# Counting TensorE's semaphore waits up through a two-step loop body and taking each semaphore down once at its end

## The chip, the cores and the metric

The kernel runs on one core of one Trainium2 chip. The metric is the device time of one execution in microseconds (us). Engines are named as the profile names them: PE is TensorE's matmuls, PEld its weight loads, DVE VectorE, ACT ScalarE, POOL GpSimd, SP SyncE. A "q" behind an engine's name (PEq, PEldq) means its sequencer: instructions that only wait, count or branch.

## What is computed

One transformer block on x of shape (4, 2048, 256): a modulated layer norm, attention with 16 heads of width 16 and a bias that depends on the distance of query and key, a gated residual, a second modulated layer norm, and a feed-forward part whose operands are rounded to a 4-bit format in blocks of 16. Cut to the attention, which the change touches:

```python
h = _layernorm(x) * (1 + ca) + sa
k, v, q = split(einsum('bld,ed->ble', h, w_in))           # 16 heads of width 16
logits = einsum('bhld,bhmd->bhlm', q, k) / sqrt(16) + bias # 2048 x 2048 for each of 4 x 16
attn = softmax(logits, axis=-1)
out = einsum('bhlm,bhmd->bhld', attn, v)
x = x + ga * out
```

## The kernel before

It is written out by hand, engine by engine: each engine has its own instruction stream, and semaphores tie the streams together. Four blocks follow each other: set-up, projections (q, k and v go to scratch in HBM), the attention, and the feed-forward part. No scheduler moves anything; the order on an engine is that of the code.

The attention takes 256 steps (16 heads x 4 batches x 4 chunks of 512 queries). A step goes through 16 key tiles of 128. For each, TensorE makes the logits of 128 keys x 512 queries in a bank of `p_log`, in two calls of four small matmuls that work side by side on 32 columns each: `log_products` (q times k, L815) and `log_bias` (the bias, L824). ScalarE takes the exponential of the bank into `probs` (L969) and gives the bank back (`s_bank`); there are three banks. `values` (L834) multiplies `probs` with v into `p_acc`; its matmuls are fp32 and come as two passes. Beside that TensorE works two steps ahead on `p_max` (`max_part`, L803), whose row maxima VectorE takes (L992). Products, bias and half of the values calls use rows 64 to 127 of the array, the maxima and the other half of the values rows 0 to 63, and the two halves of the array work side by side. Once in a step TensorE turns the row maxima (`shift_rows`, L843) and the output of an earlier step (`out_rows`, L849), both in banks of `p_log`.

Two steps (p = 0 and p = 1) make the body of a loop, `pe.Fori(1, STEPS // 2 - 1)`, which runs 126 times; steps 0, 1, 254 and 255 are written out. The loop ends with register arithmetic and a branch (line L928). Only TensorE has this loop; the other engines' attention streams are written out in full.

TensorE waits in two ways. `take(token, count)` waits until a semaphore has reached a count and then lowers it by that count, so that the same constants serve in every trip of the loop:

```python
def take(token, count):
    pe.wait_ge(token, count)
    pe.sem_inc(token, -count)
```

`past(done, count)` waits on a semaphore that only ever rises, against a register that the loop counts up, and then counts a semaphore of its own (`s_pturn`, L796). A body has 76 takes and 10 pasts.
Takes are on `s_bank` (ACT gave a bank back, 32 in a body), `s_slot` (DVE gave half of `p_max` back, 14), `s_pv` (the other half of a values pair is done, 14), `s_acc` (`p_acc` is copied, L948), and on DMA landings: `s_qlog`, `s_qmax`, `s_kmax`, `s_klog`, `s_vload`. At the start of each step stand `take(s_qlog[p])` and `past(s_win[p])`: the latter waits for the bias window, a DMA that POOL issues a step earlier (L1033), and for the shift rows that POOL stores behind it.

Of the kernel before, what the change touches and what calls it, by code (L numbers as in the profile page):

```python
# [20 lines left out]
def adaln_block_kernel(nc, x_in, w_in, offs, amps, sharp, w_gate, w_up, w_down, c_in, wmod, out):  # L21
# [36 lines left out]
    with ctx:  # L58
# [100 lines left out]
        with ExitStack() as st:  # L159
# [40 lines left out]
            with ExitStack() as st1:  # L200
# [13 lines left out]
                with nc.Block() as block:  # L214
                    @block.sync
                    def _(sp):
                        with sp.Fori(0, B) as b:
                            for q in range(NC):
                                sp.dma_start(X[:, bass.ds(b * NT + q * TPC, TPC), :],
                                             x_in[bass.ds(b, 1), q * CH:(q + 1) * CH, :].rearrange(  # L220
                                                 "a (t p) d -> p (a t) d", p=P)).then_inc(s_xin, 16)
# [404 lines left out]
        with ExitStack() as st:  # L626
# [64 lines left out]
            with nc.Block() as block:  # L691
# [95 lines left out]

                @block.tensor
                def _(pe):
                    def take(token, count):  # L790
                        pe.wait_ge(token, count)
                        pe.sem_inc(token, -count)  # L792

                    def past(done, count):
                        pe.wait_ge(done, count)
                        pe.sem_inc(s_pturn, 1)  # L796

                    def max_part(x, p, part):

                        hf, at = x // TPC, x % TPC * P  # L800
                        to = hf * HW + part * CH
                        for g in range(GROUPS):
                            last = nc.tensor.matmul(p_max[g * COLS:(g + 1) * COLS, x % 2, part * CH:(part + 1) * CH],  # L803
                                                    q_max[MAX_SIDE:MAX_SIDE + STACK, p, at + g * COLS:at + (g + 1) * COLS],
                                                    k_max[MAX_SIDE:MAX_SIDE + STACK, to:to + CH],
                                                    start=True, stop=True, tile_position=(MAX_SIDE, g * COLS))
                        if part == HB - 1:
                            last.then_inc(s_mx[x % 2], 1)

                    def log_products(p, kt):  # L810

                        rows = STACK + SHIFT_ROWS
                        for g in range(GROUPS):
                            at = kt * P + g * COLS
                            nc.tensor.matmul(p_log[g * COLS:(g + 1) * COLS, bank_of(POS_LOG[kt]), :],  # L815
                                             k_log[LOG_SIDE:LOG_SIDE + rows, at:at + COLS],
                                             q_log[LOG_SIDE:LOG_SIDE + rows, p, :],
                                             start=True, stop=False, tile_position=(LOG_SIDE, g * COLS))

                    def log_bias(p, kt):  # L820

                        for g in range(GROUPS):
                            y = kt * P + g * COLS
                            last = nc.tensor.matmul(p_log[g * COLS:(g + 1) * COLS, bank_of(POS_LOG[kt]), :],  # L824
                                                    pick[LOG_SIDE:LOG_SIDE + ROWS, :],
                                                    bias_win[LOG_SIDE:LOG_SIDE + ROWS, p, y:y + CH],
                                                    start=False, stop=True, tile_position=(LOG_SIDE, g * COLS))
                        last.then_inc(s_log, 1)

                    def values(r, j):  # L830

                        for g in range(QUAD):
                            kt = j * QUAD + g
                            last = nc.tensor.matmul(p_acc[g * VW:(g + 1) * VW, :], v_st[r * ROWS:(r + 1) * ROWS, kt, :],  # L834
                                                    probs[r * ROWS:(r + 1) * ROWS, kt, :],
                                                    start=(j == 0 and r == 0), stop=(j == NQ - 1 and r == 1),
                                                    tile_position=(r * ROWS, g * VW))
                        last.then_inc(s_pvend if j == NQ - 1 and r == 1 else s_pv, 1)
# [13 lines left out]
                    def step(i, p, turn, begins=False, drains=False, more=True, follows=True):  # L852

                        take(s_qlog[p], 16 * Q_DMAS)
                        past(s_win[p], 16 * (WIN_DMAS + SHIFT_DMAS) * (turn + 1))
                        def slot(x):
                            if x == 0:
                                take(s_qmax[p], 16 * Q_DMAS)
                            if p == 0 and x % TPC == 0 and not begins:
                                take(s_kmax[x // TPC], 16 * K_DMAS)  # L860
                            if x == 1:
                                past(s_row, ready(i + LEAD - 1))
                            else:
                                take(s_slot, 1)

                        def bank(kt):
                            if POS_LOG[kt] == POS_SHIFT + BANKS:
                                if follows:
                                    past(s_shT, ready(i + 1))
                            elif POS_LOG[kt] == POS_OUT + BANKS:  # L870
                                if drains:
                                    past(s_oc, ready(i - LEAD))
                            else:
                                take(s_bank, 1)

                        for j in range(NQ):
                            first, q = j * QUAD, (j + 2) % NQ
                            has_values = j >= 2 or not begins
                            if p == 0:
                                take(s_klog[j], 16 * K_DMAS)  # L880
                            for n in range(QUAD):
                                kt, x = first + n, 2 * j + n // 3
                                item = more and n in (0, 3)
                                bank(kt)
                                log_products(p, kt)
                                if item:
                                    slot(x)
                                    max_part(x, p, 0)
                                if n == 1:
                                    if has_values:  # L890
                                        if q > 0:
                                            take(s_pv, 1)
                                        elif not begins:
                                            take(s_acc, 1)
                                        if p == (0 if q < 2 else 1):
                                            take(s_vload[q], 16 * V_DMAS)
                                        values(0, q)
                                log_bias(p, kt)
                                if item:
                                    max_part(x, p, 1)  # L900
                            if has_values:
                                take(s_pv, 1)
                                values(1, q)
                            if j == 1:
                                take(s_bank, 1)
                                if follows:
                                    shift_rows(i + 1, 1 - p, bank_of(POS_SHIFT))
                            if j == 2:
                                take(s_bank, 1)
                                if drains:  # L910
                                    out_rows(p, bank_of(POS_OUT))
# [13 lines left out]
                    pe.wait_ge(s_shT, ready(0))  # L925
                    step(0, 0, 0, begins=True)
                    step(1, 1, 0)
                    with pe.Fori(1, STEPS // 2 - 1) as t2:  # L928
                        for p in range(2):
                            step(t2 * 2 + p, p, t2, drains=True)  # L930
                    step(STEPS - 2, 0, STEPS // 2 - 1, drains=True, more=False)
                    step(STEPS - 1, 1, STEPS // 2 - 1, drains=True, more=False, follows=False)
                    take(s_bank, BANKS)
# [425 lines left out]
```

## Time and profile before

| | |
|---|---|
| median of 3 runs | 4472.08 us (4452.2 to 4480.61) |
| the profiled execution | 4481.45 us |
| its span, first to last instruction | 4479.7 us |
| mean granted TensorE clock over the span | 0.958 |
| busy: PE, DVE, ACT, POOL | 90%, 76%, 62%, 22% |
| attention, first to last turn of the shift rows | 465.1 to 3738.8 us |

The attention is three quarters of the span. The profile counts PE as busy from the start of a matmul to a modelled end, so two calls that follow each other without a break overlap by about 0.17 us, and an idle time shown for PE is that much shorter than the time in which the array took nothing in.

### The profile page before, as it was taken

How to read it: one execution, taken by the hardware profiler on the slowest of the kernel's cores; microseconds unless marked ns; L12 is line 12 of the kernel's file. 1: busy time of each engine (PE TensorE's matmuls, PEld its weight loads, DVE VectorE, ACT ScalarE, POOL GpSimd, SP SyncE). 2: the span in 40 equal slices, each digit the busy share in tenths (PEclk: the TensorE clock that was granted, in tenths of full speed). 3: DMA queues.
4: the chain of work that ended last, by engine and by line, in shares of the span. 5: the costliest groups of instructions: out<-in, count | busy, mean ns of one | idle time of the engine just before them, and what ended most of it. 6: DMA issues, size and time to landing. Idle time of an engine off the chain costs nothing. (4 is left out here: it accounts for less than half of the span.)

```text
span 4479.7 us, 174097 instructions
## 1 busy us (share of the span) xinstructions
PE 4036.1 (90%) x69912; PEld 2022.1 (45%) x69912; DVE 3424.8 (76%) x5890; ACT 2755.3 (62%) x5354; POOL 979.2 (22%) x2644
## 2 busy tenths in 40 slices
PE   2397899999999999999999999999999996788888
PEld 1164344444444444444444444444444442455555
DVE  6533777777787877777777877777777775999998
ACT  1154577777777777777777777777777774222222
POOL 0000123222222223232222222232323223000000
PEclk7598899999999999999999999999999998899999
DMA  3244122121212122222212121222222111000000
GB/s 100 61 158 153 41 51 62 46 61 44 61 45 60 47 58 54 51 58 50 60 44 62 44 61 45 59 53 54 56 50 61 45 45 51 9 13 13 13 14 14
DMA packets 391544, 238.25 MB, mean 53 GB/s; under 512 B 275426, under 2 KB 365922, under 8 KB 388962
## 3 DMA queue, kind: packets, MB, share of 16 engines
q0 software_dynamic: 146432, 116.42, 10.4%
q1 hardware_dynamic: 242418, 117.69, 9.7%
q10 hardware_dynamic: 2544, 2.76, 0.2%
q14 instruction: 130, 1.06, 0.1%
q8 instruction: 20, 0.33, 0.0%
HBM read 191.11 MB, written 44.64 MB: 53 GB/s over the span
## 5 line engine op out<-in xcount | busy, mean ns | idle before, releaser
L992 DVE CUSTOM_DVE_ANT_0 half_out<-p_max,sum_tab 128x1024 bf16<-128x1024 f32 x2048 | 2490.0, 1225 | 769.2 <-PE p_max L803 766.2
L969 ACT ACTIVATE probs<-p_log 128x512 f32<-128x512 f32 x4096 | 2223.8, 597 | 796.6 <-PE p_log L824 774.1
L834 PE MATMUL p_acc<-probs,v_st 64*32 64x512 f32 x16384 | 2178.3, 600 | 46.8 <-PEq L792 21.4
L815 PE MATMUL p_log<-q_log,k_log 50*32 50x512 f16 x16384 | 1627.8, 384 | 55.2 <-PEq L792 50.0
L824 PE MATMUL p_log<-bias_win,pick 64*32 64x512 f16 x16384 | 1629.1, 383 | 2.7 <-issue 2.7
L803 PE MATMUL p_max<-k_max,q_max 48*32 48x512 f16 x16384 | 1286.6, 385 | 43.2 <-PEq L792 34.8
L815 PEld LDWEIGHTS p_log<-q_log,k_log 50*32 50x32 f16 x16384 | 494.8, 90 | 874.1 <-issue 729.2
L834 PEld LDWEIGHTS p_acc<-probs,v_st 64*32 64x32 f32 x16384 | 441.0, 105 | 234.1 <-issue 170.7
L803 PEld LDWEIGHTS p_max<-k_max,q_max 48*32 48x32 f16 x16384 | 374.9, 89 | 215.5 <-issue 122.7
L824 PEld LDWEIGHTS p_log<-bias_win,pick 64*32 64x32 f16 x16384 | 425.7, 91 | 91.7 <-issue 23.4
L1047 POOL DMA_DIRECT2D q_log<-shiftT x256 | 163.4, 638 | 1019.5 <-ACT shiftT L960 1013.2
L1307 PE MATMUL p_gu<-wguT,qT 128*128 128x512 f32 (+1 forms) x768 | 322.7, 570 | 0.9 <-DVE src L1250 0.9
L1033 POOL DMA_DIRECT2D bias_win<-g_scr x256 | 179.1, 700 | 243.1 <-PE p_log L824 219.3
L1216 ACT COPY qT<-p_t 128x896 f32<-128x896 f32 x67 | 60.7, 906 | 268.5 <-PE p_t L1299 268.5
L1307 PEld LDWEIGHTS p_gu<-wguT,qT 128*128 128x128 f32 x768 | 142.2, 192 | 156.4 <-issue 126.0
L849 PEld LDWEIGHTS p_log<-ident,accT 128*128 128x128 f32 x1024 | 107.7, 141 | 214.3 <-issue 214.2
L1067 POOL TENSOR_TENSOR o_two<-o_raw 128x136 f32<-128x136 f32 x256 | 109.8, 429 | 398.1 <-ACT o_raw L954 397.9
L1220 ACT ACTIVATE gs<-p_gu 128x704 f32<-128x704 f32 x64 | 48.5, 757 | 239.8 <-PE p_gu L1307 239.8
L1316 PE MATMUL p_dn<-wdg,qT 128*128 (+3 forms) x768 | 191.4, 391 | 2.3 <-ACT qT L1217 2.3
L1299 PE MATMUL p_t<-ident,qd 128*128 128x128 f32 (+1 forms) x536 | 75.6, 286 | 127.9 <-DVE qd L1281 127.9
L1054 POOL TENSOR_SCALAR neg_max<-row_max 128x4 f32<-128x4 f32 x256 | 54.6, 213 | 623.3 <-DVE row_max L1001 623.3
L992 DVE DVE_READ_ACCUMULATOR2_ANT half_max<- 128x1 f32 x2048 | 171.0, 83 | 0.0
(131 smaller groups left out, 2922.5 us busy)
## 6 DMA issues: line engine op xcount, KB each, us to landing
bias_win<-g_scr POOLq DMA_DIRECT2D x256, 316.0 KB, 9.0
sum_tab<-g_sum_scr POOLq DMA_DIRECT2D x64, 496.0 KB, 4.9
q_scr<-part SPq DMA_DIRECT2D x32, 384.0 KB, 2.4
k_scr<-part SPq DMA_DIRECT2D x32, 384.0 KB, 2.7
k_max<-k_scr SPq DMA_DIRECT2D x128, 96.0 KB
q_max<-q_scr SPq DMA_DIRECT2D x256, 48.0 KB
k_log<-k_scr SPq DMA_DIRECT2D x256, 48.0 KB
q_log<-q_scr SPq DMA_DIRECT2D x256, 48.0 KB
```

What stands on the lines that cost most here:

```text
L803: last = nc.tensor.matmul(p_max[g * COLS:(g + 1) * COLS, x % 2, part * CH:(part + 1) * CH], q_max[MAX_SIDE:MAX_SIDE + STACK, p, at + g * C ...
L815: nc.tensor.matmul(p_log[g * COLS:(g + 1) * COLS, bank_of(POS_LOG[kt]), :], k_log[LOG_SIDE:LOG_SIDE + rows, at:at + COLS], q_log[LOG_SIDE: ...
L824: last = nc.tensor.matmul(p_log[g * COLS:(g + 1) * COLS, bank_of(POS_LOG[kt]), :], pick[LOG_SIDE:LOG_SIDE + ROWS, :], bias_win[LOG_SIDE:LO ...
L834: last = nc.tensor.matmul(p_acc[g * VW:(g + 1) * VW, :], v_st[r * ROWS:(r + 1) * ROWS, kt, :], probs[r * ROWS:(r + 1) * ROWS, kt, :], star ...
L849: last = nc.tensor.transpose(p_log[:, bank, t * P:(t + 1) * P], accT[:, pr, t * P:(t + 1) * P], ident[:])
L969: nc.scalar.activation(probs[:, kt, :], p_log[:, bank_of(POS_LOG[kt]), :], ACT.Exp).then_inc(s_bank, 1)
L992: nc.vector.tensor_tensor_reduce(out=half_out[:, x % 2, :], in0=p_max[:, x % 2, :], in1=sum_tab[:, h % 2, at:at + HW], scale=1.0, scalar=- ...
L1033: pool.dma_start(bias_win[LOG_SIDE:LOG_SIDE + ROWS, i % 2, :], bass.AP(g_scr, h * G2 + c * CH, [[H * G2, 2], [1, COLS], [1, WIN]])).then_i ...
L1047: pool.dma_start(q_log[at:at + SHIFT_ROWS, s % 2, :].rearrange("r (t p) -> r t p", p=P), shiftT[:, s % 2, :]).then_inc(s_win[s % 2], 16)
L1067: nc.gpsimd.tensor_tensor(o_two[:], o_raw[:, i % 2, :, 0:2, :], o_raw[:, i % 2, :, 2:4, :], ALU.add).then_inc(s_two, 1)
L1307: last = nc.tensor.matmul(p_gu[:, at:end], qT[:, 1 - u, f * P:(f + 1) * P], wguT[:, f, at:end], start=(f == 0), stop=(f == FC - 1))
L1316: last = nc.tensor.matmul(p_dn[:, 0:D], qT[0:rows, u, D + k * P:D + (k + 1) * P], gain, start=(k == 0), stop=(k == FT - 1))
```

## The change

`take` no longer lowers the semaphore. It keeps, while the program is built, how much of each semaphore has been waited for, and waits for the running sum. `settle` lowers each semaphore that was waited for by its sum. It stands after steps 0 and 1 and at the end of the loop's body.
```diff
                     def take(token, count):
-                        pe.wait_ge(token, count)
-                        pe.sem_inc(token, -count)
+                        taken[token.name] = (token, taken.get(token.name, (token, 0))[1] + count)
+                        pe.wait_ge(token, taken[token.name][1])
+
+                    def settle():
+                        for token, count in taken.values():
+                            pe.sem_inc(token, -count)
+                        taken.clear()
...
                     step(1, 1, 0)
+                    settle()
                     with pe.Fori(1, STEPS // 2 - 1) as t2:
                         for p in range(2):
                             step(t2 * 2 + p, p, t2, drains=True)
+                        settle()
```

The order of matmuls, copies and DMAs is the same on every engine. In the built program a loop body has 39 semaphore instructions: 18 that `settle` makes, one behind the other, 10 of `past`, and 11 that only wait. `settle` has 18 because that many semaphores are taken in a body: two each of `s_qlog`, `s_qmax`, `s_kmax`, four each of `s_klog`, `s_vload`, and `s_bank`, `s_slot`, `s_pv`, `s_acc`. Of the 76 waits 60 are part of a weight load, 4 of a register instruction, and 12 are in the 11 instructions that only wait (eight of those in p = 0, where a DMA's landing is waited for at the same load).

## Rows read from the trace of the kernel before

**Rows 1.** The page's busy time, share of the span and instructions of three engines.
```profile
PE 4036.1 (90%) x69912; PEld 2022.1 (45%) x69912; DVE 3424.8 (76%) x5890; ACT 2755.3 (62%) x5354; POOL 979.2 (22%) x2644
```
**Rows 2.** Waits of PE, 480 to 3730 us: us in total, times, longest us.
```profile
PE p_log L815 <- PEq L792: 45.7, 25, 5.3
PE p_acc L834 <- PEq L792: 20.5, 12, 3.6
```
**Rows 3.** Line L843, a quiet stretch: count, ns min/median/max, first and last start.
```profile
L843 PE MATMUL p_log<-ident_h,shift x11: 219/219/219, 1230.5 to 1354.7; 128*8 128x128 f16 x11
```
**Rows 4.** Line L792 over the whole span.
```profile
L792 PEldq EVENT_SEMAPHORE  x9726: 51/51/51, 425.3 to 3768.1; - x199
```
**Rows 5.** Timeline of PE around the loop's branch: start us, us, what, [idle before].
```profile
1273.31 1.04 PE L834 MATMUL p_acc<-probs,v_st 64*32 64x512 f32 x8
1274.39 0.40 PE L815 MATMUL p_log<-q_log,k_log 50*32 50x512 f16 x4
...
1274.86 0.40 PE L824 MATMUL p_log<-bias_win,pick 64*32 64x512 f16 x4
...
1275.09 0.39 PE L815 MATMUL p_log<-q_log,k_log 50*32 50x512 f16 x4
...
1275.31 0.39 PE L824 MATMUL p_log<-bias_win,pick 64*32 64x512 f16 x4
...
1275.74 0.39 PE L824 MATMUL p_log<-bias_win,pick 64*32 64x512 f16 x4
```
**Rows 6.** PE's sequencer there: the loop's arithmetic, and L792 from 1274.05 to 1274.78.
```profile
L928 PEldq ALU_OP  x1: 36/36/36, 1273.2 to 1273.2; - x1
L792 PEldq EVENT_SEMAPHORE  x5: 51/51/51, 1274.1 to 1274.7; - x5
```
**Rows 7.** Timeline: ACT gives a bank back, TensorE goes on.
```profile
1275.32 0.60 ACT L969 ACTIVATE probs<-p_log 128x512 f32<-128x512 f32 x1 [0.66 <-PE p_log L824]
...
1276.03 0.13 PEld L815 LDWEIGHTS p_log<-q_log,k_log 50*32 50x32 f16 x4 [0.40 <-issue]
```
**Rows 8.** Timeline, feed-forward part: a load that has the wait itself.
```profile
4104.58 0.88 DVE L1250 TENSOR_TENSOR src<-gs,p_gu 128x704 f32<-128x704 f32 x1
...
4105.51 0.19 PEld L1307 LDWEIGHTS p_gu<-wguT,qT 128*128 128x128 f32 x1 [0.23 <-DVE src L1250]
```
**Rows 9.** The sequencer's own instructions ahead of that load and behind it.
```profile
L1303 PEldq FUSED_REGOPS  x1: 37/37/37, 4104.6 to 4104.6; - x1
L1311 PEldq FUSED_REGOPS  x1: 37/37/37, 4105.6 to 4105.6; - x1
```
**Rows 10.** Timeline: the copy of `p_acc`, and products and bias around the values call that waits.
```profile
1255.61 0.60 ACT L948 COPY accT<-p_acc 128x512 f32<-128x512 f32 x1
...
1255.99 0.39 PE L815 MATMUL p_log<-q_log,k_log 50*32 50x512 f16 x4
...
1256.54 0.40 PE L824 MATMUL p_log<-bias_win,pick 64*32 64x512 f16 x4
```
**Rows 11.** Stretches: us, busy (instructions) of PE, PEld, DVE, ACT, POOL, PEclk, DMA.
```profile
1804.48:1823.55 19.07, 14.89 (x265) 6.42 (x262) 10.03 (x19) 9.89 (x20) 4.11 (x11) 0.82 0.39 77
2010.20:2025.61 15.41, 13.98 (x266) 6.38 (x262) 10.03 (x19) 9.72 (x20) 4.10 (x11) 0.89 0.42 85
2319.92:2333.68 13.76, 12.45 (x265) 5.81 (x261) 9.95 (x19) 9.65 (x20) 3.64 (x10) 1.00 0.26 64
...
988.00:994.00 6.00, 3.63 (x68) 1.98 (x76) 2.15 (x6) 1.96 (x5) 0.66 (x4) 0.80 0.56 89
...
3264.00:3270.00 6.00, 4.14 (x104) 2.00 (x95) 3.00 (x5) 3.15 (x6) 1.44 (x3) 1.00 0.10 16
```
**Rows 12.** Timeline of PE: three starts behind idle times.
```profile
990.31 0.40 PE L815 MATMUL p_log<-q_log,k_log 50*32 50x512 f16 x4 [2.38 <-PEq L792]
...
3266.58 0.63 PE L834 MATMUL p_acc<-probs,v_st 64*32 64x512 f32 x4 [1.86 <-PEq L792]
...
3468.95 0.63 PE L834 MATMUL p_acc<-probs,v_st 64*32 64x512 f32 x4 [2.07 <-PEq L792]
```

More of the change, by code:

```diff
@@ L789, in _ @@
                 def _(pe):
+                    taken = {}
                     def take(token, count):
-                        pe.wait_ge(token, count)
-                        pe.sem_inc(token, -count)
+                        taken[token.name] = (token, taken.get(token.name, (token, 0))[1] + count)
[4 more added lines that the diff above has]
+                        taken.clear()
                     def past(done, count):
```

## The prediction

> **What bounds the kernel now.** I read the page first: PE is busy 90% of the span, more than any other engine [rows 1]. Then, for the attention alone, PE's waits: 66 us of idle time in 3250, in 37 places, all of them at a step's start or at a load of v [rows 2]. So PE hardly ever stands still in the profile's sense, and that says little, since a busy time covers small delays between calls. The timeline shows these. Products and bias calls follow each other by 0.22 us where nothing holds them (1275.09 to 1275.31), and that is the time the rows 64 to 127 of the array need for one call [rows 5]. The quiet stretch gives the pace: ten steps in 124.2 us, 12.42 us a step, 24.84 us a body [rows 3]. Rows 64 to 127 have 32 calls of 0.215 us in a step, four values calls of two passes at 0.43 us, 10.3 us together, and with the two turns about 11. So over 1 us of a step is delay. ScalarE and VectorE wait for PE, not the reverse: ACT sat idle 0.66 us for a bias call right there [rows 7]. The kernel is bound by PE's chain, which runs through ACT's release of a bank and PE's sequencer.
>
> **What a take costs.** All takes show as L792, an instruction of 51 ns, 9726 of them recorded [rows 4]. Back to back they start 0.15 to 0.16 us apart: five from 1274.1 to 1274.7 [rows 6]. I take 0.155 us as the sequencer's price of a semaphore instruction, waiting or not.
>
> **What is removed.** Where a take really waits, its price is the path from the release to the weight load. ACT ends at 1275.32 + 0.60 = 1275.92 and the load starts at 1276.03: 0.11 us [rows 7]. Where the load has the wait itself, DVE ends at 4104.58 + 0.88 = 4105.46 and the load starts at 4105.51: 0.05 us [rows 8]. So a wait on the path gains 0.06 us once it is part of the load. It is on the path where the array has run dry. In a body I find:
> - six bank waits at the fourth key tile of a quarter, as the one at 1276.03: 6 x 0.06 = 0.36 us. ACT's copy gives the bank back about when the array is free, so the whole 0.06 counts;
> - the wait for `p_acc`, twice. In p = 0 the copy ends at 1255.61 + 0.60 = 1256.21, the bias behind the values call starts at 1256.54, and the array could have taken it at 1255.99 + 0.22 = 1256.21 [rows 10]. Two takes stand there (`s_acc`, then `s_vload`), the second long satisfied; now `s_vload` is waited for ahead of `s_acc`, so 0.15 + 0.06 = 0.21 us go; in p = 1, 0.06;
> - the wait for the first half of the same values pair (`s_pv`), twice, 0.12 us;
> - small rest, a `s_slot` take that holds a bias back: 0.05 us.
>
> Together 0.8 us a body. All other takes lie under matmuls that are still streaming, and gain nothing. The eight waits of p = 0 where a landing is waited for at the same load stay separate instructions and gain nothing.
>
> **What is added.** At the body's end 18 semaphore instructions stand one behind the other: 18 x 0.155 = 2.8 us. They begin where the loop's arithmetic now begins, 1273.2 [rows 6], perhaps 0.1 earlier. Can they run ahead, under the last values call, which ends at 1273.31 + 1.04 = 1274.35 [rows 5]? They can, by 1.1 us; but behind them still come arithmetic, branch, the register move and the wait for the window, which take from 1273.2 to 1274.39 today. That chain already ends exactly when the array gets free: it has no slack. Two of its takes (`s_qlog`, `s_klog`) go into other instructions, 0.3 us. So the first products of the next body start 0.1 earlier + 2.8 - 0.3 = 2.4 us later, at 1276.8, and PE sits idle 2.4 us in each body. Some comes back at once: the takes ahead of the first maxima hold the first bias 0.47 us behind its products (1274.39 to 1274.86) where 0.22 would do [rows 5], and they shrink to one, 0.25 us. Net at the head: +2.15 us. ACT has only three banks (3 x 0.6 us) and has emptied them before 2.4 us are over, and PE is itself the bound, so nobody makes up for it. What is queued behind the 18 on PE: everything; ACT, DVE, and POOL's window load, which follows the logits, all slide with it.
>
> Net of semaphores: 2.15 - 0.8 = +1.35 us a body, 126 bodies and one settle more: 127 x 1.35 = +171 us.
>
> **The clock.** PE now idles 0.04 us at the head; with 2.4 us per body it may lose its clock. The trace has such idle times from late DMAs. Of the idle times in the attention over 2 us, eleven, all were followed by a granted clock of 1.2 GHz for a few us; the shortest is 2.07 [rows 12], and behind the one of 2.38 us the stretch has a mean clock of 0.80 [rows 11, 12]. Of twelve between 1.0 and 1.9 us four were; the longest of them, 1.86, was not [rows 11, 12]. So I take it that 17 of 20 bodies lose it. The price: a step with an idle time of 1.29 us and a clock of 0.89 took 15.41 us, one with 1.17 us and 1.00 took 13.76, and PE was busy 13.98 against 12.45 us [rows 11]: 1.5 to 1.65, say 1.55 us. 127 x 0.85 x 1.55 = +167 us.
>
> The Trainium skill (TensorE: Matmul & The Clock Gate, "Why this matters for your kernels") warns only of idle gaps between bursts that are longer than this one. By it the clock would mostly hold, which is my second case below; the eleven idle times speak for the first.
>
> **What is given back.** Late DMAs now stall PE at the head of a body: 45.7 us in 25 waits, up to 5.3 each [rows 2]. A stall up to 2.4 us long disappears in the new one: 30 us by those 25. Ten of them cost a fall of the clock already, 10 x 1.55 = 15 us, which I have counted again. -45 us.
>
> **Sum**, against the profiled execution: 4481.5 + 171 + 167 - 45 = 4775 us. The median of the runs shown lies 9.4 us under it, so the time is **4765 us**.
>
> **Rivals.**
> - *The clock holds* (0.18). For it: four of twelve shorter idle times only. Then the clock's term is nil: 4481.5 + 171 - 45 = 4608, 4600 as a median, up to 4640 when one body in five falls.
> - *The sequencer runs ahead, and it gets faster* (0.10). If waits that are part of loads wait in a queue behind the sequencer, it could come to the 18 lowerings long before the last values call, and they would cost nothing. It decides once the sequencer is 2.4 us ahead at the body's end. Then 0.8 us of waits and 0.3 of the head's 0.45 us go: 127 x 1.1 = 140 us, 4341, or 4332 as a median. Against it: in the feed-forward part the sequencer did nothing between 4104.6 and 4105.6, and its next own instruction came just behind the load that had waited until 4105.51 [rows 8, 9], And the lowering of `s_pv` must not come before the wait for it, or that would never end; so it has to keep this order. The last such wait is met a few tenths of a us before 1273.2.
> - The Trainium skill (Perfetto Trace Analysis, "Tensor Engine Instruction (MATMUL, LD_WEIGHTS)") has the sequencer ready for its next instruction as soon as a TensorE instruction is pushed into the wait queue, before its semaphores are met. That is the faster case; no row here shows the sequencer past a load that waits.
> - *Nothing changes* (0.04): savings twice mine (1.6 us) and lowerings without a wait at half the price (18 x 0.08 = 1.4 us, of which 1.0 shows): within 1% of 4472.
> - *The clock falls for longer* (0.06). The step with a 4.1 us idle time and clock 0.82 took 19.07 us [rows 11], 2.5 us more than a step of 12.42 and its idle time explain. 127 x 2.5 = 318: 4481.5 + 171 + 318 - 60 = 4910, 4900 as a median.
>
> The bounds of the unknowns: a lowering costs between 0.151 (nearest rows, back to back) and 0.19 us (the mean with what stands between); savings 0.4 to 1.2 us; the clock's price 1.3 to 2.0 us. These give 4700 to 4870 within my case. The range takes in the case that the clock holds: 4590 to 4880; it leaves out the faster case, no change, and most of the long fall.
>
> **Chances.** My case 0.62, and with the cases above: faster by over 1% 0.10, within 1% (what a measurement can tell from no change) 0.04, slower by over 1% 0.86.
>
> **What would show it.** The line of the wait in `take` has 11 semaphore instructions a body instead of 76, and a new line, that of `settle`, has 18 in a row, 0.15 us apart. PE's waits get about 126 idle times of 2.4 us ahead of the products, put down to PEq. The body (L843 to the next but one) takes 26.2 us where the clock holds and about 27.7 where it falls, and then a body's mean clock is about 0.95 where the quiet ones have 1.00. Load starts follow ACT's end by 0.05 us at the fourth key tile. I am wrong if the 18 lie under the values call (no idle time at the head), if the lowerings are closer than 0.1 us, or if the clock stays at 1.00.

## The result, and the profile after

| | before | after |
|---|---|---|
| median | 4466.65 us (4452.2 to 4480.61, 4 runs) | 4721.15 us (4715.52 to 4728.44, 4 runs) |
| profiled execution, its span | 4481.45, 4479.7 us | 4728.44, 4726.7 us |
| mean granted clock over the span | 0.958 | 0.915 |
| attention, first to last turn of the shift rows | 465.1 to 3738.8 us | 460.8 to 3972.6 us |

The changed kernel is slower: the ratio is 1.0571, with a 95% interval of 1.0532 to 1.061. Nearly all of it is in the attention, 3273.7 us before and 3511.8 us now (238 us of the span's 247). The page of the changed kernel: busy time, the granted clock in slices, and the queue that loads instructions (packets, MB, share):

```profile
PE 4060.2 (86%) x69912; PEld 1965.1 (42%) x69912; DVE 3432.4 (73%) x5890; ACT 2757.8 (58%) x5354; POOL 974.4 (21%) x2644
...
PEclk7697999999999999999999999999999997799999
...
q8 instruction: 20, 0.33, 0.0%
```

PE is busy for about as many microseconds as in [rows 1], but only 86% of the span. PE's waits from 480 to 3990 us, which answer to [rows 2]:

```profile
PE p_log L822 <- issue: 264.9, 111, 2.4
PE p_log L822 <- DMA k_log<-k_scr: 65.4, 16, 6.0
```

111 waits of about 2.4 us, all ahead of the products (now L822): one at the head of nearly each body, and the other 16 heads are those where a load of k is late as well. So a wait that was not there before stands in every trip. The two lines of the change, over the whole span and in the body from 1054 to 1082 us (columns as in [rows 3]; L798 is the lowering in `settle`, L794 the `wait_ge` in `take` where it stayed an instruction):

```profile
L798 PEldq EVENT_SEMAPHORE  x2286: 51/51/51, 490.7 to 3961.9; - x191
...
L794 PEldq EVENT_SEMAPHORE  x1408: 51/51/51, 441.7 to 4006.1; - x176
...
L798 PEldq EVENT_SEMAPHORE  x18: 51/51/51, 1071.2 to 1073.8; - x18
```

2286 = 127 x 18 lowerings, and eighteen from 1071.2 to 1073.8 are 17 intervals of 0.15 us. The load ahead of them is that of the body's last values, which has the wait for `s_pv` itself:

```profile
1071.23 0.30 PEld L841 LDWEIGHTS p_acc<-probs,v_st 64*32 64x32 f32 x8
```

In all 127 bodies the first lowering starts 0.02 to 0.06 us behind that load, never before it. What they do to PE shows in the timeline at the end of another body (start us, us, what, idle before and what ended it):

```profile
1044.11 1.02 PE L841 MATMUL p_acc<-probs,v_st 64*32 64x512 f32 x8
1047.55 0.40 PE L822 MATMUL p_log<-q_log,k_log 50*32 50x512 f16 x4 [2.41 <-issue]
...
1047.77 0.40 PE L831 MATMUL p_log<-bias_win,pick 64*32 64x512 f16 x4
...
1048.33 0.67 PE L831 MATMUL p_log<-bias_win,pick 64*32 64x512 f16 x4
...
1049.18 0.67 PE L831 MATMUL p_log<-bias_win,pick 64*32 64x512 f16 x4
...
1049.61 0.67 PE L822 MATMUL p_log<-q_log,k_log 50*32 50x512 f16 x4
```

Against [rows 5]: the products follow the start of the last values call by 3.44 us instead of 1.08 (+2.36), the bias comes 0.22 us behind the products and no longer 0.47, so it is 2.11 us late. Then, half a microsecond after the first bias, every matmul takes 0.67 us instead of 0.40: the clock has gone down. Ten quiet bodies, and three single ones with their clock (columns as in [rows 3] and [rows 11]):

```profile
L850 PE MATMUL p_log<-ident_h,shift x21: 219/219/220, 1054.5 to 1327.5; 128*8 128x128 f16 x21
```
```profile
942.47:969.70 27.23, 24.87 (x527) 11.24 (x523) 19.97 (x37) 19.15 (x39) 7.24 (x20) 0.94 0.17 42
...
1054.54:1081.80 27.26, 24.89 (x527) 11.26 (x523) 19.97 (x37) 19.16 (x39) 7.25 (x20) 0.94 0.17 42
889.72:915.25 25.53, 23.16 (x527) 10.12 (x523) 19.88 (x37) 19.10 (x39) 7.25 (x20) 1.00 0.18 45
```

A quiet body takes 273.0 / 10 = 27.3 us, where it took 24.84 [rows 3]. Of 127 bodies one kept its clock, that from 889.72, though its idle time was 2.37 us as in its neighbours: it took 25.53 us and PE was busy 23.16 us in it, against 24.89. So the same work costs 27.29 - 25.53 = 1.76 us more where the clock falls, and without the fall the change costs 25.53 - 24.84 = 0.69 us a body.

The savings are there too. Where a bank is given back, the load now has the wait itself (L978 is ACT's exponential):

```profile
1058.78 0.60 ACT L978 ACTIVATE probs<-p_log 128x512 f32<-128x512 f32 x1 [0.17 <-PE p_log L831]
...
1059.43 0.10 PEld L822 LDWEIGHTS p_log<-q_log,k_log 50*32 50x32 f16 x4 [0.33 <-ACT probs L978]
1059.44 0.39 PE L822 MATMUL p_log<-q_log,k_log 50*32 50x512 f16 x3
```

ACT ends at 1059.38, the load starts 0.05 us later and its matmul 0.01 us behind it. Before, the load came 0.11 us after ACT's end [rows 7], and its matmul another 0.04 us later:

```profile
1276.07 0.40 PE L815 MATMUL p_log<-q_log,k_log 50*32 50x512 f16 x4
```

A wait on the path has become 0.09 us cheaper, not 0.06. The half of a body that has no loop end in it, from the turn of the shift rows in p = 0 to that in p = 1, takes 11.52 us instead of 12.20: 0.68 us saved in a step.

### The profile page after: what moved, and what is told of

It reads as the page before. It is cut to its first block and busy times, and to the rows that moved or that the text cites. A ratio compares the mean times of both kernels' runs of the same rounds, so it can differ in the third digit from the quotient of the medians.

```text
span 4726.7 us, 168066 instructions
## 1 busy us (share of the span) xinstructions
PE 4060.2 (86%) x69912; PEld 1965.1 (42%) x69912; DVE 3432.4 (73%) x5890; ACT 2757.8 (58%) x5354; POOL 974.4 (21%) x2644
## 5 line engine op out<-in xcount | busy, mean ns | idle before, releaser
L978 ACT ACTIVATE probs<-p_log 128x512 f32<-128x512 f32 x4096 | 2226.5, 598 | 1062.7 <-PE p_log L831 1050.3
L841 PE MATMUL p_acc<-probs,v_st 64*32 64x512 f32 x16384 | 2322.0, 639 | 0.5 <-PE p_acc L841 0.2
L822 PE MATMUL p_log<-q_log,k_log 50*32 50x512 f16 x16384 | 1721.1, 403 | 335.0 <-issue 264.9
L831 PE MATMUL p_log<-bias_win,pick 64*32 64x512 f16 x16384 | 1726.9, 404 | 0.0
L810 PE MATMUL p_max<-k_max,q_max 48*32 48x512 f16 x16384 | 1373.4, 412 | 33.7 <-DMA q_max<-q_scr 31.0
L822 PEld LDWEIGHTS p_log<-q_log,k_log 50*32 50x32 f16 x16384 | 465.0, 96 | 1048.9 <-issue 438.1
L831 PEld LDWEIGHTS p_log<-bias_win,pick 64*32 64x32 f16 x16384 | 465.6, 96 | 271.8 <-issue 147.9
L856 PE MATMUL p_log<-ident,accT 128*128 128x128 f32 x1024 | 169.5, 289 | 0.0
```

The costliest lines, as they stand in the source:

```text
L856: last = nc.tensor.transpose(p_log[:, bank, t * P:(t + 1) * P], accT[:, pr, t * P:(t + 1) * P], ident[:])
L978: nc.scalar.activation(probs[:, kt, :], p_log[:, bank_of(POS_LOG[kt]), :], ACT.Exp).then_inc(s_bank, 1)
```

## Experiments

A body is timed as above, from one turn of the shift rows to the next but one, as a median over 127 bodies; "idle" is PE's longest idle time in it (median). All ratios are to runs of the kernel before on the same chip.

| kernel | median us | ratio, 95% interval | body us | idle us |
|---|---|---|---|---|
| before | | 1 | 24.84 | 0.13 |
| after | 4721 | 1.0571 (1.0532 to 1.061) | 27.29 | 2.41 |
| e1_spread | 4297 | 0.9633 (0.9598 to 0.9668) | 23.50 | 0.03 |
| e11_all_but_bank | 4349 | 0.974 (0.9714 to 0.9766) | 23.79 | 0.00 |
| e4_nine | 4388 | 0.9833 (0.9808 to 0.9859) | 24.31 | 1.02 |
| e12_bank_spread | 4415 | 0.9894 (0.9876 to 0.9912) | 24.41 | 0.18 |
| e6_bank_only | 4416 | 0.9886 (0.9861 to 0.9912) | 24.49 | 0.18 |
| e10_sixes | 4451 | 0.9979 (0.9964 to 0.9994) | 24.86 | 0.54 |
| e7_before_18_spread | 4518 | 1.0123 (1.0096 to 1.0149) | 25.49 | 0.43 |
| e3b_keep_warm | 4552 | 1.0195 (1.0168 to 1.0222) | 25.76 | 0.54 |
| e8_fourteen | 4591 | 1.027 (1.0236 to 1.0303) | 26.69 | 1.78 |
| e2_before_18 | 4902 | 1.0969 (1.0927 to 1.1011) | 28.85 | 2.79 |
| e5_four_steps | 4934 | 1.1021 (1.095 to 1.1092) | see below | |
| e9_before_four | 5358 | 1.2015 (1.1983 to 1.2047) | see below | |

**The lowerings taken out of their block.** Theory: the change has a cost (the block, and the clock behind it) and a saving (the waits), and they can be parted. The rivals: a lowering costs the same anywhere; or the saving is not real.

```diff
-                    def settle():
-                        for token, count in taken.values():
-                            pe.sem_inc(token, -count)
-                        taken.clear()
+                    def lower(p, n):
+                        if p:
+                            token = (EARLY + LATE)[n]
+                            pe.sem_inc(token, -taken.pop(token.name)[1])
...
                                 log_bias(p, kt)
                                 if item:
                                     max_part(x, p, 1)
+                                if more:
+                                    lower(p, kt)
...
+                            if more and j == 3:
+                                lower(p, 16)
+                                lower(p, 17)
```

> The changed kernel, but the 18 lowerings no longer stand in one block: each stands alone behind one of the key tiles of the body's second step (the last two behind its last values). All waits still count up. Theory (two things cost in the changed kernel: the block of 18 that nothing covers, and the lower clock behind it; the waits themselves save about 1.4 us a body, read from the two traces): with the block gone the idle stretch at the loop's end is back to about 0.2 us and the clock holds in the attention at 1.0, so a body takes 24.84 - 1.4 + 0 to 0.4 = 23.4 to 23.9 us and the span is 4480 - 127 x 1.2 = about 4330 us. Rival A (a lowering costs its 0.151 us wherever it stands): 24.84 - 1.4 + 18 x 0.151 = 26.2 us a body, about 4650 us. Rival B (waits without a lowering behind them save nothing; the gain read in the trace is an effect of the lower clock's slack): 24.84 us or more, 4480 us or more.

Measured: 4297 us, 23.50 us a body. The turns of the shift rows in a quiet stretch, 14 steps in 164.1 us, and the page's first row:

```profile
L853 PE MATMUL p_log<-ident_h,shift x15: 219/219/220, 765.4 to 929.5; 128*8 128x128 f16 x15
```
```profile
PE 3873.2 (90%) x69912; PEld 1853.8 (43%) x69912; DVE 3423.8 (80%) x5890; ACT 2748.3 (64%) x5354; POOL 978.8 (23%) x2644
```

Both rivals fall. Eighteen lowerings behind matmuls that are still queued are nearly free: eight of them stand in the half of the body that has no loop end, and it takes 11.55 us, against 11.52 in the changed kernel, where it holds none. The waits save 24.84 - 23.50 = 1.34 us a body. PE is busy 163 us less than before [rows 1] for the same matmuls: delays inside what the profile counts as busy time are gone. This version beats both kernels, by 3.7% and by 8.9% (0.9633 / 1.0571).

**The added cost without the savings.**

```diff
                         for p in range(2):
                             step(t2 * 2 + p, p, t2, drains=True)
+                        for _ in range(18):
+                            pe.sem_inc(s_pturn, 1)
```

> The kernel before, every wait taken down at once as it was, with 18 more counts of TensorE on a semaphore that nobody waits for, in one block at the end of each loop body: the change's added cost without its savings. Theory (18 semaphore instructions at 0.151 us stand uncovered whatever they count, and the idle stretch lowers the clock): TensorE stands idle 2.4 to 2.7 us a body longer, the head comes 2.1 to 2.3 us later, the clock costs 1.76 us: 24.84 + 2.2 + 1.76 = 28.8 us a body, less some 75 us of stalls absorbed over the kernel: 4480 + 127 x 3.96 - 75 = about 4910 us. Rival (the changed kernel's time comes from its waits, which at a high count or late lowering hold the producers or are dearer themselves, and not from the block): 4480 to 4560 us.

Measured: 4902 us, 28.85 us a body, idle 2.79 us. The block costs what it costs whatever it counts, and nothing in the changed kernel's time has to be put down to its waits. The clock is another matter. The idle time is longer than in the changed kernel, and yet 14 of the 127 bodies kept their clock. One where it fell and one where it held (columns as in [rows 11]), and the idle time in the latter:

```profile
684.37:713.22 28.85, 25.92 (x527) 12.39 (x523) 19.81 (x37) 19.15 (x39) 7.28 (x20) 0.94 0.16 40
713.22:740.75 27.53, 24.50 (x526) 11.73 (x522) 19.88 (x37) 19.09 (x39) 7.27 (x20) 1.00 0.15 39
```
```profile
734.93 0.40 PE L815 MATMUL p_log<-q_log,k_log 50*32 50x512 f16 x4 [2.79 <-PEq L792]
```

The fall costs 28.85 - 27.53 = 1.32 us here. The same 18 counts, one behind each key tile:

```diff
                                 if item:
                                     max_part(x, p, 1)
+                                if p and drains and more:
+                                    pe.sem_inc(s_pturn, 1)
...
+                            if p and drains and more and j == 3:
+                                pe.sem_inc(s_pturn, 1)
+                                pe.sem_inc(s_pturn, 1)
```

> The kernel before with the same 18 idle counts a loop body as in e2_before_18, but one behind each key tile of the body's second step and the last two behind its last values. Theory (what the changed kernel pays for is the place of its lowerings, not their number: a semaphore instruction behind which matmuls still lie queued is covered): 24.84 to 25.1 us a body where the block took 28.85, so 4460 to 4500 us. Rival (each of the 18 costs its 0.151 us wherever it stands): 24.84 + 2.7 = 27.5 us a body, about 4800 us.

Measured: 4518 us, 25.49 us a body, somewhat more than the theory's 25.1 but far from the rival's 27.5. Here 0.65 us a body stay visible, about half of it as idle time at the loop's end (0.43 us, before 0.13), where two counts stand with the arithmetic and the branch. One and the same 18 instructions cost 0.65 us spread and 4.01 us in a block.

**The clock's share.** Nine matmuls of zeros behind the last values of each body, in the changed kernel, give the array work while the sequencer is at its block:

```diff
+                        for _ in range(warm):
+                            last = nc.tensor.matmul(p_acc[3 * VW:4 * VW, :], zeros[r * ROWS:(r + 1) * ROWS, 0:VW],
+                                                    zeros[r * ROWS:(r + 1) * ROWS, :], start=False, stop=False,
+                                                    tile_position=(r * ROWS, 3 * VW))
...
-                                values(1, q)
+                                values(1, q, 9 if p and j == 3 and drains and more else 0)
```

> The changed kernel with nine matmuls of zeros (64 rows, 512 columns, added to the sum in PSUM, which they leave as it is) queued behind the last values of each body, so that TensorE has work while its sequencer makes the 18 lowerings. Nothing else is moved. Theory (of the 2.45 us that a body takes longer than before, 1.76 us are the clock's and 0.69 us the block's head less the savings): the zeros take about 9 x 0.21 = 1.9 us of the 2.4 us that TensorE stood idle, the clock holds, and a body takes 27.29 - 1.76 = 25.5 us: 4480 + 127 x 0.69 less some 20 us of stalls that lie in the slack = about 4550 us, with a mean granted clock in the attention of 0.99. Rival (the clock's fall hides in the idle stretch or is only a companion of it; the block alone costs the 2.45 us): 4720 us as in the changed kernel, whatever the clock shows.

Measured: 4552 us, 25.76 us a body. The timeline at a body's end, and ten quiet bodies:

```profile
3551.53 1.03 PE L843 MATMUL p_acc<-probs,v_st 64*32 64x512 f32 x8
3552.40 2.10 PE L848 MATMUL p_acc<-zeros 64*32 64x512 f16 x9
3555.02 0.40 PE L824 MATMUL p_log<-q_log,k_log 50*32 50x512 f16 x4 [0.51 <-issue]
...
3555.23 0.41 PE L833 MATMUL p_log<-bias_win,pick 64*32 64x512 f16 x4
```
```profile
L856 PE MATMUL p_log<-ident_h,shift x21: 219/219/219, 3534.7 to 3792.4; 128*8 128x128 f16 x21
```

The products start 3.49 us behind the last values call, as late as in the changed kernel (3.44), but the idle time is 0.51 us and the matmuls stay at 0.40 us. With work added the kernel became 169 us faster. 27.29 - 25.76 = 1.53 us a body, by this run, or 1.76, by the one body that kept its clock, are the clock's and not the block's.

**How long a block.** With 9 lowerings in the block and 9 spread, and with 14 and 4 (only the lists differ; the block calls `lower(LATE)` where `settle()` stood):

```diff
+                    EARLY = [s_qlog[0], s_qmax[0], *s_klog, *s_kmax, s_vload[0]]
+                    LATE = [s_vload[1], s_qlog[1], s_bank, s_qmax[1], s_slot, s_vload[2], s_pv, s_vload[3], s_acc]
...
+                                if more and p and kt < 9:
+                                    lower(EARLY[kt:kt + 1])
```

> The changed kernel with 9 of the lowerings made one by one behind the first nine key tiles of the body's second step, and the other 9 in one block at the body's end. Theory: the block is half as long (9 x 0.151 = 1.36 us), the head's delay falls from 2.1 to about 0.75 us, the idle stretch of TensorE to about 1.0 us, and that is short enough for the clock to hold: 24.84 - 1.4 + 0.75 = 24.2 us a body, 4480 - 127 x 0.65 = about 4400 us, mean granted clock of the attention back to 0.99. Rival (any idle stretch of about a microsecond at this place lowers the clock): 1.76 us a body on top, about 4620 us, clock 0.93 to 0.95 in the attention.

> As e4_nine, but with 14 lowerings in the block at the end and 4 spread. The idle stretch of TensorE was 1.02 us with 9 in the block (clock held) and 2.41 us with 18 (clock fell in nearly every body); 14 should give 1.02 + 5 x 0.153 = 1.78 us. The block costs 24.31 + 5 x 0.155 = 25.1 us a body. Theory A (an idle stretch of this length leaves the clock up): 25.1 us, about 4480 us, clock 0.98 in the attention. Theory B (it lowers the clock as 2.4 us does): 26.6 us, about 4650 us, clock 0.93.

Measured: nine take 4388 us and 24.31 us a body, idle 1.02 us, and the clock holds, as expected. Fourteen take 4591 us: between the two theories. The idle time is 1.78 us in each body, and the bodies come in two kinds:

```profile
1111.73:1138.40 26.67, 24.88 (x527) 10.96 (x523) 19.98 (x37) 19.27 (x39) 7.25 (x20) 0.94 0.15 39
1138.40:1163.36 24.96, 23.18 (x526) 10.19 (x522) 19.88 (x37) 19.11 (x39) 7.26 (x20) 1.00 0.18 46
```

Of the 109 bodies without a late load, 71 took about 26.7 us and 38 about 25.0, in the order low, low, high over long stretches. The kinds differ by 1.71 us, all of it clock, so the same idle time does lower the clock or doesn't. At 1.02 us it never fell for that, at 1.78 in two of three bodies, at 2.41 in all but one, at 2.79 (e2_before_18) in 113 of 127. So the length of the idle time alone doesn't decide, and no run was made to find what else does.

Six lowerings at three places each, as e1_spread but for this:

```diff
-                                if more:
-                                    lower(p, kt)
+                                if more and kt in (5, 11):
+                                    for n in range(6):
+                                        lower(p, kt - 5 + n)
...
-                                lower(p, 16)
-                                lower(p, 17)
+                                for n in range(12, 18):
+                                    lower(p, n)
```

> As e1_spread, but the 18 lowerings stand in three blocks of six: behind the 6th and the 12th key tile of the body's second step and at the body's end. Theory (a block is covered as far as matmuls lie queued ahead of it, some 0.35 us: the block of 9 left 1.02 us idle for 1.36, the block of 18 left 2.41 for 2.72): each block of 0.91 us shows 0.5 us, 23.5 + 3 x 0.5 = 25.0 us a body, clock held: 4297 + 190 = about 4485 us. Rival (in the middle of a step more work lies queued and a block of six is covered there): 23.5 + 0.5 = 24.0 us, about 4360 us.

Measured: 4451 us, 24.86 us a body, idle 0.54 at the loop's end. The theory holds, and its size is good to 0.15 us: (24.86 - 23.50) / 3 = 0.45 us for a block of 0.91, as a mean. What lies queued ahead covers about 0.4 us, some three lowerings. It is not the same at each place. From one turn (shift or output rows) to the next, as medians, the stretch with the first block takes 8.86 us against 8.53 in e1_spread, that with the second 3.73 against 3.11, that with the third 9.26 against 8.80: 0.33, 0.62 and 0.46 us.

**Where the savings are.** Only the bank waits counted up, then all others:

```diff
                     def take(token, count):
+                        if token is not s_bank:
+                            pe.wait_ge(token, count)
+                            pe.sem_inc(token, -count)
+                            return
```

> The changed kernel with only the waits on the PSUM banks (s_bank, 26 a body) counting up and lowered once at the body's end; every other wait is taken down at once as before. Theory (the saving sits in the bank waits that TensorE really stands at, six a body at 0.09 to 0.10 us each, and one lowering at the end costs about 0.15 us or less): 24.84 - 0.55 + 0.1 = 24.4 us a body, about 4405 us. Rival A (the whole saving of 1.34 us a body is in the bank waits, the others save nothing): 23.6 us, about 4310 us. Rival B (it is in the others: values, accumulator, slot): 24.8 us, 4460 us.

> As e6_bank_only, but its one lowering stands behind the 12th key tile of the body's second step and not at the body's end. Theory (a lowering at the loop's end is partly uncovered, one in the step's middle is covered): 24.49 - 0.1 = 24.4 us a body, about 4403 us. Rival (a single lowering at the end is covered too): 24.49 us, 4415 us as e6_bank_only.

> The complement of e6_bank_only, with the lowerings spread as in e1_spread: the waits on the PSUM banks are taken down at once as before, all others count up, and their 17 lowerings stand one by one behind the key tiles of the body's second step. Theory (e6_bank_only took 24.49 us a body, 0.35 us less than before with about 0.05 to 0.15 us of its one lowering uncovered, so the bank waits save 0.4 to 0.5 us of the 1.34 us and the others 0.85 to 0.95): 24.84 - 0.9 = 23.95 us a body, 4460 - 127 x 0.9 = about 4347 us. Rival (savings don't add: whichever waits are left lose the whole gain): 24.5 us or more, 4415 us or more.

Measured: 4416, 4415 and 4349 us. (A body has 32 waits on a bank, not the 26 of the first expectation.) The bank waits save 0.35 to 0.43 us a body, the others 24.84 - 23.79 = 1.05; together 1.4 to 1.5, about the 1.34 of all. In the half of the body without a loop end (12.20 us before) the bank waits save 12.20 - 11.98 = 0.22 us and the others 12.20 - 11.81 = 0.39, of 0.68 with all. So the savings add, and more than half of them is outside of the banks. Whether one lowering is covered at the loop's end stays open: the two bodies differ by 0.08 us in the theory's direction, but the times don't differ.

**A body of four steps.** It was meant to halve the block's share.

```diff
-                    with pe.Fori(1, STEPS // 2 - 1) as t2:
-                        for p in range(2):
-                            step(t2 * 2 + p, p, t2, drains=True)
+                    for p in range(2):
+                        step(2 + p, p, 1, drains=True)
+                    settle()
+                    for p in range(2):
+                        step(4 + p, p, 2, drains=True)
+                    settle()
+                    with pe.Fori(0, (STEPS - 8) // 4) as t4:
+                        for n in range(4):
+                            step(t4 * 4 + (6 + n), n % 2, t4 * 2 + (3 + n // 2), drains=True)
                         settle()
```

> The changed kernel with a loop body of four steps instead of two (steps 2 to 5 stand ahead of the loop in two pairs), so that the 18 lowerings in a block come once in four steps, 62 times in the loop. Theory (the block costs 25.76 - 23.50 = 2.26 us by e3b_keep_warm against e1_spread, the clock 27.29 - 25.76 = 1.53 us, the waits save 24.84 - 23.50 = 1.34 us per two steps): four steps take 49.68 - 2.68 + 2.26 + 1.53 = 50.8 us, 1.1 us more than before: 4460 + 70 less some 20 of stalls absorbed = about 4510 us. Rival A (a fall of the clock needs the idle stretch to come every 27 us, not every 50): 49.3 us, about 4430 us. Rival B (counting up over four steps costs in itself): over 4560 us.

Measured: 4934 us, off by 424 us. By its time that is Rival B's case, which had no upper end (over 4560), so its cause had to be looked at: counting up over four steps, or the body's length. PE's waits from 480 to 3990 us, and the instruction queue on its page:

```profile
PE p_log L822 <- issue: 422.4, 68, 10.7
```
```profile
q8 instruction: 642, 10.52, 0.9%
```

62 trips move 622 packets and 10.2 MB more than the kernels with two steps in the body: ten packets of 16.4 KB a trip. The page's other instruction queue, q14, stays at 129 packets. So the kernel before got the same long body, with its waits as they were (the loop as in the diff above, without `settle`):

> The kernel before, every wait as it was, with a loop body of four steps (62 trips; steps 2 to 5 written out ahead of it). Nothing counts up and there is no block of lowerings. In e5_four_steps, which had the longer body too, the profile's queue of instructions moved 10.52 MB in 642 packets (0.33 MB in 20 before and after), and TensorE stood idle 5 to 6 us once a trip instead of 2.4. Theory A (a body of four steps is fetched again on every trip, whatever its waits do, and the fetch is late by 3.4 to 3.6 us at the trip's start): instructions of about 10 MB again, and per trip 3.5 us of idle time and 1.5 to 3 us of a fallen clock, 62 x 5 to 6.5 = 310 to 400 less some 40 of stalls absorbed: about 4780 us, 4730 to 4830. Theory B (the loss of e5_four_steps came from counting up over four steps): 4440 to 4465 us, 0.33 MB of instructions.

Measured: 5358 us, far over the 4780 that I expected, and the instruction queue is at work again:

```profile
q8 instruction: 704, 11.53, 0.9%
```
```profile
PE p_log L815 <- PEq L792: 214.9, 101, 5.8
PE p_log L815 <- issue: 176.4, 100, 5.9
PE p_acc L834 <- PEq L792: 54.0, 52, 3.2
```

Counting up over four steps is cleared: with the same long body the form that counts up is 424 us faster. What both pay for is the body's length: (704 - 20) / 62 = 11 packets a trip, and not one stall at a trip's start but several in it (201 waits ahead of products from 480 to 3990 us, which are 54 trips). That a late instruction load ends each of these idle times was not shown; the packets and the idle times come together in both long bodies and in neither short one. The Trainium skill (Runtime: NRT & Kernel Launch, "Instruction fetch mechanics") gives TensorE an instruction store of 2048 instructions, refilled in blocks of 16 KiB. The packets' size agrees. A trip of four steps has 2283 recorded instructions in e9_before_four and 2171 in e5_four_steps, over 2048; a body of two steps has 1143 before and 1096 after, under it. The Trainium skill's same section also says that a taken branch whose target isn't in the current window of two pages must fetch the target's page first. By that the body of two steps, over four pages of 256 instructions, would be fetched on every trip as well; with 20 packets in the whole run it was not. What these runs show is that a loop of 1143 recorded instructions is not fetched again and one of 2171 is.

## Why the prediction was right, and where its sizes were off

The time fell 44 us under the forecast of 4765, well inside the range, by the likeliest case. By its own steps:

- *The block's place and length.* 18 x 0.155 = 2.8 us, 2.4 us idle, bias +2.15: measured 0.15 us each, idle 2.41 us, bias +2.11. The lowerings start right behind the last wait for `s_pv` and not earlier, so the faster rival fell. The idle times show as "issue" and not, as forecast, as PEq. What the Trainium skill states of the wait queue (Perfetto Trace Analysis, named in the prediction), read as that rival, does not hold here: eighteen lowerings without a wait stayed behind one load that waits, in every body. e1_spread and e10_sixes show how far cover goes: about 0.4 us.
- *Net of semaphores* it is +0.69 us a body instead of +1.35: 88 us instead of 171. Two steps are in this. The savings of 0.8 us were mis-sized: in the half without a loop end the prediction's terms make 0.18 (banks) + 0.21 (accumulator) + 0.06 + 0.03 = 0.48 us, and 12.20 - 11.52 = 0.68 were saved. A wait on the path gains 0.09 us and not 0.06, since I read only from the release to the load; the matmul then follows its load by 0.01 us, where it came 0.04 later before. And "nobody makes up for it" failed: in the other half the terms give 2.15 - 0.32 = +1.83 us, and the body that kept its clock has 25.53 - 24.84 + 0.68 = +1.37. Beside the larger savings, part of the delay itself is made up: the idle time is 2.41 - 0.03 = 2.38 us longer than in e1_spread, the body 25.53 - 23.50 = 2.03 us. What makes up the 0.35 us was not tried; that banks which ACT had long emptied save the waits of the next tiles is argued only.
- *The clock.* It falls in 126 of 127 bodies instead of 17 of 20, and costs 1.76 us by the one body that kept it, 1.53 by e3b_keep_warm, instead of 1.55: 222 us instead of 167 by the former. The direction held. The reading behind it (idle times over 2 us are followed by 1.2 GHz; in the trace before there are twelve of them from 480 us on, not eleven, and all were) holds in nearly all of this kernel's bodies but is no rule: one body here kept its clock behind 2.37 us, and 14 bodies of e2_before_18 behind about 2.8 us. The Trainium skill's warning (TensorE: Matmul & The Clock Gate, "Why this matters for your kernels") is for longer idle times than these; here 2.41 us were enough, 1.78 us in two of three bodies (e8_fourteen), and 2.8 us in 113 of 127 (e2_before_18).
- *Stalls absorbed.* 45 us foreseen. The attention takes 3273.7 - 127.5 x 24.84 = 107 us more than its quiet pace before and 3511.8 - 127.5 x 27.29 = 32 us after, so 75 us went into the new idle time, with the falls of the clock that stalls had caused before.

The sum with the measured terms, 88 + 222 - 75 = 235 us, against 238 in the attention. The terms missed by -83, +55 and -30 us. The clock's miss cancels part of the other two, so the total (-44) was nearer than the largest of its terms: that is partly luck. Of the rivals, "the clock holds" was a body of 25.5 us instead of the 26.2 I had; e3b_keep_warm is that case, 4552 us where 4600 was given.

## What to carry to other kernels

A semaphore instruction of TensorE costs 0.15 us of its sequencer here, and it is free only while matmuls lie queued ahead of it, which covered about 0.4 us in these runs: count waits up so that they ride on the loads, but take the semaphores down one at a time between matmul groups, never in a block at a loop's end. An idle time of 2 us in every trip was paid twice in nearly every body, the second time by the clock (1.3 to 1.8 us), and before a block can be called cheap its idle time must be compared with those that the trace shows at a fallen clock. Before a loop body is made longer, compare its instruction count and the bytes on the instruction queue: here twice the length cost the kernel before 20%.

## What the runs showed that was not expected

- Useless matmuls made a kernel 3.6% faster (4552 against 4721 us), by holding the clock through 2.1 us of 2.6.
- With 1.78 us of idle time in each body the clock fell in two bodies and held in the third, over and over (26.7, 26.7, 25.0 us).
- With 2.79 us, longer than in the changed kernel, it held in 14 of 127 bodies, where the changed kernel with 2.41 us kept it in one.
- A body of four steps made the instruction queue move 10 to 11 packets of 16.4 KB a trip, and the kernel before 5358 us long. With the same long body the form that counts up took 424 us less; its waits saved 1.34 us in two steps, 170 us, where the body was short, and where the rest comes from was not looked for.
